# Softmax sums in a graph-network kernel: products with a tile of ones in place of GpSimd's additions

## The chip, the cores and the metric

One core of one Trainium2 chip runs the whole kernel. The metric is the device time of one execution in microseconds (us), the median of several runs.

## What is computed

Four graph layers follow one another on x, of 32 batches with 256 nodes and 512 features; each ends in a residual addition and a layer normalisation over the 512 features. Only the first layer is touched here:

```
q = einsum('c,bcn->bn', wq, x);  k = einsum('c,bcn->bn', wk, x)
scores = q[:, None, :] + k[:, :, None]
scores = where(scores > 0, scores, 0.01 * scores)
att = softmax(scores, axis=-1)                      # 512 x 512 for each batch
agg = einsum('bcn,bmn->bcm', x, att)
out = relu(einsum('oc,bcm->bom', wm, agg) + bm[None, :, None])
x = layernorm(x + out)
```

The layers two and four build a kernel matrix over the 256 nodes from cosine similarities and from Gaussian distances, and layer three is one product with a fixed matrix.

## The kernel before

Everything of a batch stays on the chip: 512 KB are loaded, and 512 KB stored at the end. Two batches are in work at a time, s = 0 and s = 1, each with its own buffers and four of the eight PSUM banks. The order of the work on every engine is written out by hand; the engines are tied by semaphores, counted up by the batch. There are 32 batches: 16 turns of two, the first of which begins in `start` (among the preparation of the weights) and in a first seam, and 15 passes of a loop. A pass has two middle slots and two seam slots. In a seam slot one sequence (s) is in a graph-kernel layer, while the other (r) ends its batch jr and begins its next batch jn with the attention layer. The second seam of a pass ends at the loop's edge.

Numbers are kept in two parts, a high one rounded to the fast format F32R and a low one with the rest; a product of two such numbers is made of three products, high by high, high by low and low by high.

The attention of batch jn is made as four tiles of 128 x 512, indexed by the node n on the partitions (512 of them in four tiles), with m along the row. ScalarE makes the sloped exponentials (`low_slope`, into ATT), VectorE takes the maximum with the other slope (`attention`, line 917), ScalarE rounds to the high half (`split_att`, ATH), VectorE subtracts for the low half (`split_att`, ATL, through the helper on line 809). TensorE's `aggregate` (lines 371 and 375) multiplies: for each tile four products with the high half, then a wait for the low half, then two products with it; all tiles accumulate into banks 3 and 0. The seam places tiles 0 and 1 ahead of the first gram product and tiles 2 and 3 behind it.

The softmax needs the sum over n for every m. GpSimd adds the four ATT tiles into the first (`add_att`, line 1199); ScalarE's third slope tile waits for the first of these additions, since tiles 1 and 2 share a buffer. TensorE's `softmax_sums` (line 384) multiplies the summed tile, in four squares of 128 as the stationary side, with a column of ones, each product in two passes. The sums come out as 128 x 4, m on the partitions. VectorE takes the reciprocal of these 4 columns (line 927) and spreads them over four squares (line 928). TensorE's `sum_rows` flips the squares (through the helper on line 311), so that the row of reciprocals stands on all partitions, ScalarE copies it out of PSUM (`sum_row`), and VectorE multiplies both halves of the aggregate by it (`scale_agg`, line 935). Then follow ScalarE's relu, the residual addition, the statistics, the normalising (line 879), and TensorE's transposes of the new x (line 311 again) at the end of the slot. VectorE's list goes on with `norm_squares` (988), `cosine_start` (972) and `split_xt` (the low half of the transposed x), which the first products of the next slot need; behind the transposes TensorE has four more flips, `norm_rows`.

Of the kernel before, what the change touches and what calls it, by code (L numbers as in the profile page):

```python
# [43 lines left out]
def gnn_stack(nc, x, adj, wq, wk, bm, w1l, w1g, w1v, w1o, gate1, sigma1, bias2,  # L44
# [9 lines left out]
    with ctx:  # L54
# [10 lines left out]
        ident = sbuf("ident", [P, P])  # L65
        ones = sbuf("ones", [P, 1])
        adj_rhs_hi = sbuf("adj_rhs_hi", [P, NT, nodes + 2], F32R)
# [28 lines left out]
        b_col = [sbuf(f"b_col{s}", [P, FT]) for s in range(2)]  # L96
        rsum = [sbuf(f"rsum{s}", [P, FT]) for s in range(2)]
        stats = [sbuf(f"stats{s}", [P, NT, 6]) for s in range(2)]
# [61 lines left out]
        atl_ready = sems("atl_ready")  # L160
        att_sum = sems("att_sum")
        s_done = sems("s_done")
        agg_done = sems("agg_done")
        smat_ready = sems("smat_ready")
        rb_done = sems("rb_done")
        rrow_ready = sems("rrow_ready")
        scaled_ready = sems("scaled_ready")
# [125 lines left out]
        def _(pe):  # L293
# [69 lines left out]
            def aggregate(s, j, tiles, jp=None):  # L363

                if jp is not None:
                    pe.wait_ge(res_ready[s], jp * 8 + 7)
                for t in tiles:
                    pe.wait_ge(ath_ready[s], j * 4 + (t + 1))
                    for o, bank in enumerate((3, 0)):
                        for y in (YTH, YTL):  # L370
                            mm(psum[s][:, bank, :], y[s][:, t, o * P:(o + 1) * P], ATH[s][t],  # L371
                               start=(t == 0 and y is YTH), stop=False)
                    pe.wait_ge(atl_ready[s], j * 4 + (t + 1))
                    for o, bank in enumerate((3, 0)):
                        last = mm(psum[s][:, bank, :], YTH[s][:, t, o * P:(o + 1) * P], ATL[s][t],  # L375
                                  start=False, stop=(t == FT - 1))
                        if t == FT - 1:
                            last.then_inc(agg_done[s], 1)

            def softmax_sums(s, j):  # L380

                pe.wait_ge(att_sum[s], j * 3 + 3)
                for t in range(FT):
                    last = mm(psum[s][:, 2, t:t + 1], ATT[s][0][:, t * P:(t + 1) * P], ones[:],  # L384
                              start=True, stop=True)
                last.then_inc(s_done[s], 1)

            def sum_rows(s, j):

                pe.wait_ge(smat_ready[s], j + 1)  # L390
                for t in range(FT):
                    last = flip(psum[s][:, 1, t * P:(t + 1) * P], squares(M[s][:, 3, :])[:, t, :])
                last.then_inc(rb_done[s], 1)


# [100 lines left out]
            def start():  # L496

                prepare(0)
                pe.wait_ge(adj_prep, 1)
                adj_x(0, 0)  # L500
                prepare(1)
                k_rows(0, 0)
                prepare(2)
                prepare(3)
                prepare(4)
                aggregate(0, 0, (0, 1, 2, 3))
                prepare(5)
                softmax_sums(0, 0)
                sum_rows(0, 0)
                prepare(6)  # L510
                prepare(7)
                transpose_x(0, 0, 0)
# [20 lines left out]
            def seam_slot(s, js, l, r, jr, jn):  # L533
# [23 lines left out]
                if jn is not None:  # L557
                    aggregate(r, jn, (2, 3))
                    softmax_sums(r, jn)
                gram(s, js, l, 0, 1)  # L560
                if jn is not None:
                    sum_rows(r, jn)
                gram(s, js, l, 1, 0)
# [26 lines left out]
        def _(act):  # L590
# [43 lines left out]
            def low_slope(s, j, t):  # L634

                if t == 0:
                    act.wait_ge(cols_exp[s], j + 1)
                    act.wait_ge(rows_exp[s], j * 2 + 1)
                if t == 2:
                    act.wait_ge(att_sum[s], j * 3 + 1)  # L640
                    act.wait_ge(atl_ready[s], j * 4 + 2)
                run(ATT[s][t], M[s][:, 1, :], scale=b_col[s][:, t:t + 1]).then_inc(btmp_ready[s], 1)

            def split_att(s, j, t):
# [3 lines left out]
                run(ATH[s][t], ATT[s][t]).then_inc(ath_ready[s], 1)  # L648

            def sum_row(s, j):  # L650
                act.wait_ge(rb_done[s], j + 1)
                run(M[s][:, 0, :], psum[s][:, 1, :]).then_inc(rrow_ready[s], 1)

# [57 lines left out]
            def start():  # L711
# [14 lines left out]
                prepare(5)  # L726
                sum_row(0, 0)
                relu_rows(0, 0)
# [17 lines left out]
            def seam_slot(s, js, l, r, jr, jn):  # L746
# [20 lines left out]
                if jn is not None:  # L767
                    sum_row(r, jn)
                    relu_rows(r, jn)
# [25 lines left out]
        def _(dve):  # L795
# [23 lines left out]
            nc.vector.memset(minus_half[:], -0.5)  # L819
            nc.vector.memset(ones[:], 1.0)  # L820
            dve.wait_ge(adj_loaded, 16 * 5)
# [101 lines left out]

            def sum_squares(s, j):

                dve.wait_ge(s_done[s], j + 1)
                own(s, j, nc.vector.reciprocal(rsum[s][:], psum[s][:, 2, 0:FT]))
                nc.vector.tensor_copy(squares(M[s][:, 3, :]),
                                      rsum[s][:].unsqueeze(2).to_broadcast([P, FT, P])).then_inc(smat_ready[s], 1)

            def scale_agg(s, j):
                dve.wait_ge(rrow_ready[s], j + 1)
                for o, bank in enumerate((3, 0)):
                    dve.wait_ge(agg_done[s], j * 2 + (o + 1))
                    tt(M[s][:, 1 + o, :], psum[s][:, bank, :], M[s][:, 0, :],
                       ALU.mult).then_inc(scaled_ready[s], 1)
# [107 lines left out]
            def start():  # L1044
# [17 lines left out]
                prepare(5)  # L1062
                sum_squares(0, 0)
                scale_agg(0, 0)
# [33 lines left out]
            def seam_slot(s, js, l, r, jr, jn):  # L1098
# [35 lines left out]
                if jn is not None:  # L1134
                    sum_squares(r, jn)
                    scale_agg(r, jn)
# [44 lines left out]
        def _(pool):  # L1181
# [9 lines left out]

            def add_att(s, j, tiles):

                pool.wait_ge(atl_ready[s], j * 4 + 1)
                for t in tiles:
                    pool.wait_ge(att_ready[s], j * 4 + (t + 1))
                    if t > 1:
                        pool.wait_ge(att_sum[s], j * 3 + (t - 1))
                    nc.gpsimd.tensor_tensor(ATT[s][0], ATT[s][0], ATT[s][t], ALU.add).then_inc(att_sum[s], 1)  # L1199

            def inverse_std(s, j, layer):
# [13 lines left out]
            def seam_slot(s, js, l, r, jr, jn):  # L1215
                if jn is not None:
                    split_x(r, jn)
                if jn is not None:
                    add_att(r, jn, (1,))
                if jr is not None:  # L1220
                    inverse_std(r, jr, 3)
                if jn is not None:
                    add_att(r, jn, (2, 3))
                    inverse_std(r, jn, 0)
                inverse_norm(s, js, l)

            split_x(0, 0)
            add_att(0, 0, (1, 2, 3))
            inverse_std(0, 0, 0)
# [41 lines left out]
```

## Time and profile before

| | |
|---|---|
| median of 3 runs | 2306.62 us (2304.38 to 2306.8) |
| span of the profiled execution | 2302.1 us |
| TensorE products | 2238.5 us busy, 97% of the span |
| TensorE weight loads | 2054.4 us busy, 89% |
| VectorE | 1815.2 us busy, 79% |
| ScalarE | 814.1 us busy, 35% |
| GpSimd | 377.2 us busy, 16% |

The span runs from the first to the last instruction of one profiled execution; the time of a run contains what lies around it as well, and the page gives no time of its own for the profiled execution beside its span. In the views PE is TensorE's products and PEld its weight loads, DVE is VectorE, ACT ScalarE, POOL GpSimd. The ends of products are modelled, and products overlap, so that rates are read from start to start.

### The profile page before, as it was taken

The numbers are of one execution on the slowest core, as the hardware profiler recorded it, in microseconds if no ns is written. First come the engines' busy times: TensorE is split into PE (matmuls) and PEld (weight loads), VectorE is DVE, ScalarE is ACT, GpSimd is POOL, SyncE is SP. The second block draws the span as 40 slices with busy tenths as digits, with TensorE's granted clock in tenths as the row PEclk, the third lists the DMA queues.
The fourth block names the chain that finished last, engine by engine and source line by source line (L and its number), as shares of the span: only waits on it lengthen the run. The fifth ranks groups of instructions, "written<-read, shape, count | busy, mean of one in ns | idle before, by whom it ended". The sixth has DMA issues, their size and how long they took to land.

```text
span 2302.1 us, 39592 instructions
## 1 busy us (share of the span) xinstructions
PE 2238.5 (97%) x15204; PEld 2054.4 (89%) x15204; DVE 1815.2 (79%) x4601; ACT 814.1 (35%) x1513; POOL 377.2 (16%) x326
## 2 busy tenths in 40 slices
PE   7999999999999999999999999999999999999997
PEld 6898898989989899898988989899898998989896
DVE  7678787786878878788787877878788787887875
ACT  5424233342423424233242333424234242342421
POOL 1112021120211112011120211202111021111200
PEclk9999999999999999999999999999999999999998
DMA  5000000010000100000000000100001000000000
GB/s 183 10 1 25 15 10 29 1 38 2 10 29 2 37 1 10 29 10 29 1 23 16 10 29 1 38 2 10 29 1 38 1 11 29 10 29 1 19 1 19
DMA packets 23709, 45.45 MB, mean 20 GB/s; under 512 B 2624, under 2 KB 2880, under 8 KB 23488
## 3 DMA queue, kind: packets, MB, share of 16 engines
q1 hardware_dynamic: 23488, 42.48, 5.4%
q8 instruction: 142, 2.33, 0.4%
q14 instruction: 79, 0.65, 0.1%
HBM read 25.70 MB, written 16.78 MB: 18 GB/s over the span
## 4 chain that ended last, share of the span: by engine, by line
PE 82%; DVE 11%; issue 4%; ACT 1%; DMA 1%; POOL 0%; SPq 0%; DVEq 0%; POOLq 0%; ACTq 0%
PE psum L303 19%; PE psum L441 14%; PE psum L307 10%; PE psum L419 10%; PE psum L425 9%; PE psum L420 9%; PE psum L311 7%; DVE zs L809 5%; DVE full L917 2%; PE psum L375 2%; DVE stats L865 2%; PE psum L371 1%; PE psum L384 1%; ACT vs L592 1%; DVE full L1031 1%
## 5 line engine op out<-in xcount | busy, mean ns | idle before, releaser
L441 PE MATMUL psum<-zs 128*128 128x256 f32 x3072 | 398.5, 284 | 0.0
L441 PEld LDWEIGHTS psum<-zs 128*128 128x128 f32 x3072 | 382.7, 191 | 4.9
L592 ACT ACTIVATE zs<-psum 128x512 fp32r<-128x512 f32 (+1 forms) x456 | 239.3, 533 | 403.9 <-PE psum L425 314.3
L1203 POOL TENSOR_TENSOR rstd<-veps,minus_half 128x2 f32<-128x2 f32 x128 | 102.4, 800 | 1251.7 <-DVE veps L874 1251.7
L809 DVE TENSOR_TENSOR zs<-psum,zs 128x512 fp32r<-128x512 f32 (+1 forms) x456 | 266.6, 610 | 31.8 <-ACT zs L592 31.2
L592 ACT ACTIVATE vs<-psum 128x512 fp32r<-128x512 f32 x128 | 76.7, 599 | 552.0 <-PE psum L307 552.0
L311 PE MATMUL psum<-ident,full 128*128 128x128 f32 x1412 | 195.5, 278 | 48.4 <-issue 30.2
L311 PEld LDWEIGHTS psum<-ident,full 128*128 128x128 f32 x1412 | 164.8, 142 | 67.5 <-issue 38.7
L1199 POOL TENSOR_TENSOR full<-full 128x512 f32<-128x512 f32 x96 | 145.4, 1514 | 440.0 <-DVE zs L809 433.0
L865 DVE BATCH_NORM_STATS2 stats<-full 128x6 f32<-128x512 f32 x256 | 163.4, 680 | 0.0
L1031 DVE SCALAR_TENSOR_TENSOR full<-psum,rdeg,full 128x512 f32<-128x512 f32 x128 | 95.9, 749 | 82.3 <-PE psum L307 82.3
L879 DVE TENSOR_SCALAR full<-full,mv,rstd 128x512 f32<-128x512 f32 x256 | 128.1, 542 | 34.6 <-POOL rstd L1203 34.6
L809 DVE TENSOR_TENSOR zs<-full,vs 128x512 fp32r<-128x512 f32 x128 | 148.9, 1203 | 1.3
L303 PE MATMUL psum<-vs,zs 128*128 128x512 f32 x512 | 140.1, 396 | 0.7 <-ACT zs L592 0.7
L371 PE MATMUL psum<-vs,zs 128*128 128x512 f32 x512 | 139.3, 393 | 0.8 <-ACT vs L592 0.8
L419 PE MATMUL psum<-xs,w0l_hi 128*128 128x256 f32 x512 | 138.5, 301 | 0.3 <-ACT xs L592 0.3
L420 PE MATMUL psum<-xs,w0l_lo 128*128 128x256 f32 x512 | 134.8, 292 | 0.0
L419 PE MATMUL psum<-xs,w1g_hi 128*128 128x256 f32 x512 | 130.6, 288 | 0.0
L419 PE MATMUL psum<-xs,w1l_hi 128*128 128x256 f32 x512 | 130.6, 287 | 0.0
L419 PE MATMUL psum<-xs,w0g_hi 128*128 128x256 f32 x512 | 130.6, 288 | 0.0
L809 DVE TENSOR_TENSOR vs<-psum,vs 128x512 fp32r<-128x512 f32 x128 | 88.0, 687 | 52.4 <-ACT vs L592 52.4
L303 PE MATMUL psum<-w0vo_hi,xs 128*128 128x512 f32 x512 | 129.2, 394 | 0.0
(139 smaller groups left out, 5104.5 us busy)
## 6 DMA issues: line engine op xcount, KB each, us to landing
full<-in_x_dram SPq DMA_DIRECT2D x32, 512.0 KB, 3.6
out_dram<-full SPq DMA_DIRECT2D x32, 512.0 KB, 2.8
full<-in_L_gnn_W_lang_dram SPq DMA_DIRECT2D x2, 1024.0 KB, 5.5
full<-in_L_gnn_W_V_dram SPq DMA_DIRECT2D x2, 1024.0 KB, 7.1
full<-in_L_gnn_W_O_dram SPq DMA_DIRECT2D x2, 1024.0 KB, 5.8
full<-in_L_gnn_W_grav_dram SPq DMA_DIRECT2D x2, 1024.0 KB, 5.5
full<-in_adj_dram SPq DMA_DIRECT2D x1, 256.0 KB, 2.6
bias_row<-in_L_gnn_bias_dram SPq DMA_DIRECT2D x1, 256.0 KB, 7.2
```

Source lines behind the costliest of these rows:

```text
L303: mm(dst, a, b, start=(n == 0), stop=False)
L307: ins = mm(dst, a, b, start=False, stop=(n == len(last) - 1))
L311: return mm(dst, src, ident[:], is_transpose=True, start=True, stop=True)
L371: mm(psum[s][:, bank, :], y[s][:, t, o * P:(o + 1) * P], ATH[s][t], start=(t == 0 and y is YTH), stop=False)
L419: mm(dst, wh[:, d, cols], HTH[s][:, d, :], start=(d == 0), stop=False)
L420: mm(dst, wl[:, d, cols], HTH[s][:, d, :], start=False, stop=False)
L425: last = mm(dst, wh[:, d, cols], HTL[s][:, d, :], start=False, stop=(d == FT - 1))
L441: last = mm(psum[s][:, (3, 1)[kind], n * nodes:(n + 1) * nodes], a, b, start=(i == 0), stop=(i == 3 * FT - 1))
L592: return nc.scalar.activation(dst, src, func, **kw)
L809: return tt(dst, src, plain(hi), ALU.subtract)
L865: ins = nc.vector.bn_stats(stats[s][:, n, :], CUR[s][:, n, :])
L1199: nc.gpsimd.tensor_tensor(ATT[s][0], ATT[s][0], ATT[s][t], ALU.add).then_inc(att_sum[s], 1)
```

## The change

- `ones` becomes a tile of 128 x 128 in the fast format.
- `aggregate` gains two products for each tile, one with ATH and one with ATL, both with the tile of ones as the stationary side. All eight accumulate into bank 2, which then holds the sum over n for every m, the same row on all partitions. The one with the last low half signals `s_done`.
- `softmax_sums`, `sum_rows`, ScalarE's `sum_row` and GpSimd's `add_att` go, with their semaphores; ScalarE's third slope tile no longer waits for GpSimd.
- VectorE's `sum_squares` becomes `invert_sums`: the reciprocal of the whole row of 512 columns, from PSUM into the buffer from which `scale_agg` reads.

```diff
-        ones = sbuf("ones", [P, 1])
+        ones = sbuf("ones", [P, P], F32R)
...
                 for t in tiles:
                     pe.wait_ge(ath_ready[s], j * 4 + (t + 1))
+                    mm(psum[s][:, 2, :], ones[:], ATH[s][t], start=(t == 0), stop=False)
                     for o, bank in enumerate((3, 0)):
                         for y in (YTH, YTL):
...
                     pe.wait_ge(atl_ready[s], j * 4 + (t + 1))
+                    last = mm(psum[s][:, 2, :], ones[:], ATL[s][t], start=False, stop=(t == FT - 1))
+                    if t == FT - 1:
+                        last.then_inc(s_done[s], 1)
...
-            def softmax_sums(s, j):
-
-                pe.wait_ge(att_sum[s], j * 3 + 3)
-                for t in range(FT):
-                    last = mm(psum[s][:, 2, t:t + 1], ATT[s][0][:, t * P:(t + 1) * P], ones[:],
-                              start=True, stop=True)
-                last.then_inc(s_done[s], 1)
-
-            def sum_rows(s, j):
-
-                pe.wait_ge(smat_ready[s], j + 1)
-                for t in range(FT):
-                    last = flip(psum[s][:, 1, t * P:(t + 1) * P], squares(M[s][:, 3, :])[:, t, :])
-                last.then_inc(rb_done[s], 1)
...
-                    act.wait_ge(att_sum[s], j * 3 + 1)
...
-            def sum_row(s, j):
-                act.wait_ge(rb_done[s], j + 1)
-                run(M[s][:, 0, :], psum[s][:, 1, :]).then_inc(rrow_ready[s], 1)
...
-            def sum_squares(s, j):
+            def invert_sums(s, j):
 
                 dve.wait_ge(s_done[s], j + 1)
-                own(s, j, nc.vector.reciprocal(rsum[s][:], psum[s][:, 2, 0:FT]))
-                nc.vector.tensor_copy(squares(M[s][:, 3, :]),
-                                      rsum[s][:].unsqueeze(2).to_broadcast([P, FT, P])).then_inc(smat_ready[s], 1)
+                own(s, j, nc.vector.reciprocal(M[s][:, 0, :], psum[s][:, 2, :]))
...
             def scale_agg(s, j):
-                dve.wait_ge(rrow_ready[s], j + 1)
...
-            def add_att(s, j, tiles):
-
-                pool.wait_ge(atl_ready[s], j * 4 + 1)
-                for t in tiles:
-                    pool.wait_ge(att_ready[s], j * 4 + (t + 1))
-                    if t > 1:
-                        pool.wait_ge(att_sum[s], j * 3 + (t - 1))
-                    nc.gpsimd.tensor_tensor(ATT[s][0], ATT[s][0], ATT[s][t], ALU.add).then_inc(att_sum[s], 1)
```

## Rows read from the trace of the kernel before

**Rows 1.** The page: span, and busy time of each engine (share, instructions).

```profile
span 2302.1 us, 39592 instructions
PE 2238.5 (97%) x15204; PEld 2054.4 (89%) x15204; DVE 1815.2 (79%) x4601; ACT 814.1 (35%) x1513; POOL 377.2 (16%) x326
```

**Rows 2.** Waits: who waited for whom; us in total, times, longest.

```profile
PE psum L311 <- issue: 30.2, 14, 2.4
...
PEld psum L375 <- DVE zs L809: 30.4, 62, 0.9
```

**Rows 3.** Timeline of TensorE, one seam: start us, us from first start to last end.

```profile
1018.49 1.09 PE L371 MATMUL psum<-vs,zs 128*128 128x512 f32 x4
...
1021.23 1.60 PE L441 MATMUL psum<-zs 128*128 128x256 f32 x12
1022.66 1.09 PE L371 MATMUL psum<-vs,zs 128*128 128x512 f32 x4
1023.82 0.73 PE L375 MATMUL psum<-zs 128*128 128x512 f32 x2
...
1025.52 0.73 PE L375 MATMUL psum<-zs 128*128 128x512 f32 x2
1026.08 0.95 PE L384 MATMUL psum<-ones,full 128*128 128x1 f32 x8
1026.89 1.68 PE L441 MATMUL psum<-zs 128*128 128x256 f32 x12
1028.41 0.60 PE L311 MATMUL psum<-ident,full 128*128 128x128 f32 x4
1028.76 3.11 PE L441 MATMUL psum<-zs 128*128 128x256 f32 x24
1031.71 2.00 PE L303 MATMUL psum<-w1vo_hi,xs 128*128 128x512 f32 x8
...
1037.18 1.47 PE L311 MATMUL psum<-ident,full 128*128 128x128 f32 x12
1038.52 0.39 PE L419 MATMUL psum<-xs,w0l_hi 128*128 128x256 f32 x1
```

**Rows 4.** Timeline of VectorE, the same seam.

```profile
1022.09 3.37 DVE L809 TENSOR_TENSOR zs<-full,vs 128x512 fp32r<-128x512 f32 x2
...
1027.07 0.18 DVE L927 RECIPROCAL rsum<-psum 128x4 f32<-128x4 f32 x1
...
1029.76 1.29 DVE L935 TENSOR_TENSOR full<-psum,full 128x512 f32<-128x512 f32 x2 [2.05 <-ACT full L592]
...
1035.54 1.00 DVE L879 TENSOR_SCALAR full<-full,mv,rstd 128x512 f32<-128x512 f32 x2
...
1037.39 0.68 DVE L972 SCALAR_TENSOR_TENSOR full<-psum,adj_off 128x512 f32<-128x512 f32 x1
1038.50 1.29 DVE L809 TENSOR_TENSOR xs<-psum,xs 128x512 fp32r<-128x512 f32 x2 [0.43 <-ACT xs L592]
```

**Rows 5.** Timeline of GpSimd, the same seam: the two additions.

```profile
1021.92 2.99 POOL L1199 TENSOR_TENSOR full<-full 128x512 f32<-128x512 f32 x2
```

**Rows 6.** Single lines of VectorE: count, duration ns min/median/max, starts, forms.

```profile
L846 DVE RECIPROCAL mix<-gate_tmp x2: 165/165/165, 40.8 to 41.3; 128x1 f32<-128x1 f32 x2
L1018 DVE RECIPROCAL rdeg<-degm x64: 177/178/180, 106.2 to 2286.2; 128x4 f32<-128x4 f32 x64
L927 DVE RECIPROCAL rsum<-psum x32: 173/183/184, 48.9 to 2184.2; 128x4 f32<-128x4 f32 x32
L893 DVE COPY qk<-psum x32: 156/166/167, 17.4 to 2165.3; 128x8 f32<-128x8 f32 x32
```

**Rows 7.** Timeline of TensorE, the first seam.

```profile
80.73 1.20 PE L371 MATMUL psum<-vs,zs 128*128 128x512 f32 x4 [0.51 <-ACT vs L592]
...
87.21 0.73 PE L375 MATMUL psum<-zs 128*128 128x512 f32 x2 [0.48 <-DVE zs L809]
...
95.11 1.09 PE L303 MATMUL psum<-w0vo_hi,xs 128*128 128x512 f32 x4
```

More of the change, by code:

```diff
@@ L96, in gnn_stack @@
         b_col = [sbuf(f"b_col{s}", [P, FT]) for s in range(2)]
-        rsum = [sbuf(f"rsum{s}", [P, FT]) for s in range(2)]
         stats = [sbuf(f"stats{s}", [P, NT, 6]) for s in range(2)]
@@ L160, in gnn_stack @@
         atl_ready = sems("atl_ready")
-        att_sum = sems("att_sum")
         s_done = sems("s_done")
         agg_done = sems("agg_done")
-        smat_ready = sems("smat_ready")
-        rb_done = sems("rb_done")
-        rrow_ready = sems("rrow_ready")
         scaled_ready = sems("scaled_ready")
@@ L507, in start @@
                 prepare(5)
-                softmax_sums(0, 0)
-                sum_rows(0, 0)
                 prepare(6)
@@ L558, in seam_slot @@
                     aggregate(r, jn, (2, 3))
-                    softmax_sums(r, jn)
                 gram(s, js, l, 0, 1)
-                if jn is not None:
-                    sum_rows(r, jn)
                 gram(s, js, l, 1, 0)
@@ L726, in start @@
                 prepare(5)
-                sum_row(0, 0)
                 relu_rows(0, 0)
@@ L767, in seam_slot @@
                 if jn is not None:
-                    sum_row(r, jn)
                     relu_rows(r, jn)
@@ L819, in _ @@
             nc.vector.memset(minus_half[:], -0.5)
-            nc.vector.memset(ones[:], 1.0)
+            nc.vector.memset(plain(ones[:]), 1.0)
             dve.wait_ge(adj_loaded, 16 * 5)
@@ L1062, in start @@
                 prepare(5)
-                sum_squares(0, 0)
+                invert_sums(0, 0)
                 scale_agg(0, 0)
@@ L1134, in seam_slot @@
                 if jn is not None:
-                    sum_squares(r, jn)
+                    invert_sums(r, jn)
                     scale_agg(r, jn)
@@ L1217, in seam_slot @@
                     split_x(r, jn)
-                if jn is not None:
-                    add_att(r, jn, (1,))
                 if jr is not None:
@@ L1222, in seam_slot @@
                 if jn is not None:
-                    add_att(r, jn, (2, 3))
                     inverse_std(r, jn, 0)
@@ L1227, in _ @@
             split_x(0, 0)
-            add_att(0, 0, (1, 2, 3))
             inverse_std(0, 0, 0)
```

## Prediction

> **What bounds the kernel now.** I read the page first: TensorE's product unit is busy 97% of 2302.1 us, VectorE 79%, GpSimd 16% [rows 1]. Then the waits, to see what that 3% is: apart from the gaps at the edge of the loop there is one repeated wait, for the low halves of the attention tiles (line 375 on VectorE's line 809), 62 times, two in each of the 31 seams [rows 2]. So the path that sets the end is TensorE's own program order, and an edit counts by what it adds to or takes from that order. Work of the other engines counts only where TensorE catches up with it. Third, the timelines of one seam, engine by engine [rows 3 to 5].
>
> In that seam TensorE is without a visible hole from 1018.49 to 1031.71, 13.22 us: aggregate(0,1), gram, aggregate(2,3), sums, gram, flips, two grams [rows 3]. The reader is to compare the two aggregates. The first takes 2.74 us for 12 products of 512 columns, 0.228 us each. The second, the same 12, takes 3.42 us: its products start late twice, at 1023.82 and 1025.52, which is where VectorE's pair of low halves lands. That pair takes 3.37 us, while GpSimd's two additions run beside it (1021.92, 2.99 us) [rows 4, 5].
>
> **What the change takes from TensorE, for each batch in a seam.** The eight passes of the sums run from 1026.08 to 1026.89, 0.81 us. The four flips take 0.35 us, and the gram ahead of them is 1.52 us long where the same twelve products took 1.43 us before [rows 3], so 0.09 us of turning over goes as well. The 0.68 us of lateness in the second aggregate may go too (below). In all 1.93 us.
>
> **What it adds.** Eight products with the tile of ones, 512 columns each, in the same chain of products. Their form is the aggregate's own, so I cost them at its rate: 8 x 0.228 = 1.83 us. The new stage is 32 x 0.228 = 7.31, two grams of 1.43 and the last pair of 2.95: 13.12 us against 13.22. That is 0.10 us less for each seam: the edit exchanges one TensorE cost for another of nearly the same size. Two sides for the rate: nothing excludes a lower one for a stationary tile that is always the same, but each product carries its own weight load, and in 24 products with 512 columns (1031.71 to 1037.18) the rate is again 0.228 [rows 3]. At 0.25 the loss would be 0.18 us a seam, and the seam 0.08 us longer.
>
> **Is the lateness really gone?** In the new order the first aggregate is 3.65 us long, so the second begins at 1018.49 + 3.65 + 1.43 = 1023.57. It comes to its first wait for a low half after five products, at 1024.71, and to the second after thirteen, at 1026.54. Even at their old times the halves were there by 1023.82 and 1025.52. So the added products themselves fill the wait, with about 0.9 us to spare, whether or not GpSimd's going makes VectorE faster. If it does (3.37 us towards two plain subtractions), VectorE gains some 2 us, for which no TensorE instruction waits.
>
> **GpSimd's additions, ScalarE's copy of the row, its wait for GpSimd, VectorE's copy into squares: nothing.** All of that is covered by TensorE's 13 us. On VectorE the saved time ends in a wait anyway, for the sums, which come only after the last high product with ones. That is the fourteenth of sixteen, starts at 1026.54 and ends about 0.39 us later, so at about 1027.0. The old short reciprocal started at 1027.07 [rows 4]: the new, long one starts at the same time.
>
> **The long reciprocal, the one unknown price.** It turns a row of 512 columns from PSUM, where the old one turned 4. Behind it on VectorE wait the scaling, the residual, the statistics, the normalising, the cosine start and the low half of the transposed x, which the first products of the next slot need. In the old seam scaling began at 1029.76, after the flips and ScalarE's copy: 2.7 us after 1027.0. So up to 2.7 us nothing is later than now. After that there is a little slack: the low half of the transposed x waited until 1038.50 for ScalarE, 0.43 us after VectorE was done with the cosine start (1037.39 + 0.68); TensorE arriving 0.10 us earlier leaves 0.33. So it is free up to 3.0 us, and each further microsecond is a microsecond of TensorE in each of the 15 seams in the middle of the loop. In the 15 seams that end at the loop's edge TensorE already stands for some 2 us at a time for nothing that the profile shows (14 such gaps, 30.2 us, in the row [rows 2]), so less is felt there.
>
> How long is it? The lower end is a plain operation of 512 columns from PSUM, 0.65 us (two take 1.29) [rows 4]. Among short ones, 1 column takes 165 ns and 4 columns 178, so 4.3 ns for a column; taking the 11 ns of spread of the PSUM form on top, at most 8 ns, which gives 0.18 + 508 x 0.008 = 4.25 us as the upper end. The nearest row is the old reciprocal itself, from PSUM: 183 ns for 4 columns where a PSUM copy of 8 columns takes 166 [rows 6]. The 17 ns over 4 columns are 4.25 ns a column beyond a plain operation: 0.65 + 512 x 0.00425 = 2.8 us. I take 2.8, just inside the free 3.0.
>
> The Trainium skill, VectorE: DVE Perf Modes (section Walkthrough: the 8-slice pipeline in each mode), speaks against the change here: it calls reciprocal an iterative divide with a repeat count of 8. If that means eight cycles for an element at the page's 0.96 GHz, 512 columns would take an estimated 4.3 us. By that rule the slow rival below would come true. The short rows (13 ns for 3 more columns, not 25) [rows 6] do not bear it out, but they are short.
>
> **First seam and start.** In the first seam the same stretch takes 95.11 - 80.73 = 14.38 us, because TensorE waits more there (0.48 us for VectorE in one place alone) [rows 7]. At the plain 13.12 us it gives 1.2 us back, since the attention tiles no longer wait for GpSimd. In the start, among the weight loads, the change adds eight products and takes away flips that waited; I cost it at nothing, with 1 us either way.
>
> **Sum.** 30 seams in the loop x 0.10 = 3.0, the first seam 1.2: 4.2 us less. The profiled execution spans 2302.1 us, 4.5 us below the median of the runs (2306.62), and the difference lies outside it; 2306.62 - 4.2 = 2302.4 us. That is 0.18%. About 0.2%, 4.6 us, is what a measurement of this kernel can tell from no change, so the likeliest outcome lies at the edge of it.
>
> **Rivals.**
> *The exchange holds, the reciprocal is a little too long.* At 3.0 to 3.6 us, 0 to 0.6 us in 15 seams: 0 to 9 us back, 2302 to 2311 us.
> *The reciprocal is slow, and the kernel slower.* At 4.25 us it is 1.25 us beyond the free 3.0: 15 x 1.25 = 19 us in the seams inside the loop. In the others the transposes of x catch up with the normalising, which has about 1 us to spare (its first tile ends near 1036.1 and the transposes start at 1037.18 [rows 3, 4]) where it comes 1.55 us later: some 0.5 us x 15 = 8. With the 4.2 us gain: 2306.6 + 27 - 4.2 = 2329 us. For it: no reciprocal here is longer than 4 columns. Against it: the slope.
> *The wait is not filled.* If the low halves slip as much as TensorE does, 0.68 us stays in each seam: 0.58 us longer x 31 = 18 us, 2325 us. Against it: they hang on VectorE and ScalarE, which lose work there.
> *Faster than forecast.* If the reciprocal is near 0.65 us, VectorE runs 2 us ahead, and TensorE's halt at the start of the next slot may shrink: the twelve flips ahead of its first product take 1.34 us, where three times the 0.35 us of four flips is 1.05 [rows 3]. That is up to 0.29 us x 15 = 4 us more, so 2298 us. Against it: that halt is on ScalarE, which follows TensorE's own last products.
> *The change does not relieve VectorE*, because its 3.37 us are not GpSimd's doing: the time stays as forecast, since nothing waits there.
>
> **How the numbers follow.** Forecast (2302.4, its own range 2299 to 2305) 0.50; slightly long reciprocal 0.20; slow reciprocal 0.20; wait not filled 0.03; faster 0.07. Of the forecast some two fifths lie below 2302.0: faster 0.19 + 0.07 + 0.01 = 0.27. Within 0.2%: 0.31 + 0.17 = 0.48. Slower: the rest, 0.25. The range leaves out the faster tail below 2298 and the slow reciprocal above 2322.
>
> **What would show it.** The two aggregates at 3.65 us each with no hole, values starting 13.1 us after the first aggregate; the pair of low halves on VectorE near 1.3 us; the reciprocal's own row against 2.8 us; and scaling at or before its old place in the seam. The prediction is wrong if the products with ones run at another rate than 0.228, or if TensorE shows new waits for VectorE at the transposes or the next slot's first low-half products.

## The result and the profile after

The changed kernel takes 2313.2 us (median of 5 runs, 2310.8 to 2317.61) where the kernel before takes 2306.62 (2304.38 to 2307.18): a ratio of 1.0035, 95% interval 1.0023 to 1.0048. It is slower by some 0.3%, and the interval lies wholly above 1. The profiled execution spans 2309.0 us, 6.9 more than before [rows 1].

The page after; columns as in [rows 1].

```profile
span 2309.0 us, 38988 instructions
PE 2238.9 (97%) x15076; PEld 2060.9 (89%) x15076; DVE 1834.7 (79%) x4569; ACT 795.9 (34%) x1481; POOL 231.3 (10%) x230
```

TensorE's busy time is what it was (2238.9 for 2238.5), so the 6.9 us are time in which it stands. The waits show where it stands.

```profile
PE psum L306 <- issue: 41.4, 14, 3.3
```

Of the two rows shown of before [rows 2], the wait for the low halves is gone altogether, and the gap at the loop's edge, which the profile puts down to nothing but "issue", has grown from 30.2 to 41.4 us, 0.80 us for each of its 14 passes.

TensorE's timeline of the inner seam that [rows 3] shows, after; columns: start us, us from first start to last end, and in brackets the idle time before and what ended it.

```profile
1020.60 0.39 PE L364 MATMUL psum<-vs,ones 128*128 128x512 f32 x1
...
1024.29 1.59 PE L424 MATMUL psum<-zs 128*128 128x256 f32 x12
1025.72 0.39 PE L364 MATMUL psum<-vs,ones 128*128 128x512 f32 x1
...
1029.41 4.48 PE L424 MATMUL psum<-zs 128*128 128x256 f32 x36
1033.73 2.00 PE L298 MATMUL psum<-w1vo_hi,xs 128*128 128x512 f32 x8
...
1039.20 1.84 PE L306 MATMUL psum<-ident,full 128*128 128x128 f32 x12
```

Both aggregates take 3.69 us (1020.60 to 1024.29, 1025.72 to 1029.41), and the stage up to the values 13.13 us, where before it was 13.22. What is new is at its end: the twelve flips take 1.84 us where they took 1.47 [rows 3].

VectorE's timeline of the same seam, after.

```profile
1024.20 1.35 DVE L780 TENSOR_TENSOR zs<-full,vs 128x512 fp32r<-128x512 f32 x2
...
1029.16 3.36 DVE L898 RECIPROCAL full<-psum 128x512 f32<-128x512 f32 x1 [2.08 <-PE psum L370]
1032.64 1.29 DVE L903 TENSOR_TENSOR full<-psum,full 128x512 f32<-128x512 f32 x2
...
1038.39 1.00 DVE L850 TENSOR_SCALAR full<-full,mv,rstd 128x512 f32<-128x512 f32 x2
...
1040.84 1.28 DVE L780 TENSOR_TENSOR xs<-psum,xs 128x512 fp32r<-128x512 f32 x2
```

The single line of the reciprocal, after (count, duration in ns min/median/max, starts, form).

```profile
L898 DVE RECIPROCAL full<-psum x32: 3347/3358/3358, 48.5 to 2191.5; 128x512 f32<-128x512 f32 x32
```

The pair of low halves takes 1.35 us instead of 3.37, as GpSimd no longer works beside it. The 2 us gained end in VectorE's wait for the sums (2.08). The reciprocal begins 8.56 us after the stage began (before: 8.58) and is 3.36 us long. Counted from the stage's start, the scaling comes at 12.04 us, where it came at 11.27 [rows 3, 4]: everything behind it on VectorE is 0.77 us later.

The loop's edge was not shown yet. Here it is in the kernel before, on TensorE's timeline.

```profile
1075.58 1.03 PE L311 MATMUL psum<-ident,full 128*128 128x128 f32 x8
1078.80 1.11 PE L311 MATMUL psum<-ident,full 128*128 128x128 f32 x4 [2.18 <-issue]
```

VectorE's timeline of before, the normalising that these transposes wait for.

```profile
1073.75 1.00 DVE L879 TENSOR_SCALAR full<-full,mv,rstd 128x512 f32<-128x512 f32 x2
```

The same place on TensorE's timeline after the change.

```profile
1077.82 1.03 PE L306 MATMUL psum<-ident,full 128*128 128x128 f32 x8
1082.00 1.11 PE L306 MATMUL psum<-ident,full 128*128 128x128 f32 x4 [3.15 <-issue]
```

And the normalising on VectorE's timeline after the change.

```profile
1076.83 1.00 DVE L850 TENSOR_SCALAR full<-full,mv,rstd 128x512 f32<-128x512 f32 x2
```

The eight transposes are the last work of a pass and wait for the normalised tiles; then comes the loop's branch; the four flips of `norm_rows` are the first work of the next pass. Add start and length of the normalising and take that from the start of the four flips: 1078.80 - 1074.75 = 4.05 us before, 1082.00 - 1077.83 = 4.17 after; over 14 passes a mean of 4.03 before and 3.98 after (3.73 to 4.32 over both). This suggests that the gap does not begin where the products stop. It is counted from the last wait ahead of the branch (the turned loop below shows it), and what TensorE has queued when that wait is released covers part of it: before, the transposes began 0.83 us after the normalising, after 0 us.

**The 6.9 us, from first aggregate product to first aggregate product over the whole trace.** Inner seam to edge seam: 38.40 us became 38.62, 15 x 0.22 = 3.3 (0.10 less in the stage, 0.31 more at the start of the next slot). Edge seam to the next inner one: 101.39 became 101.85, 14 x 0.46 = 6.4. In it the gap is +0.80 and the stage -0.10; the other -0.24 is left over, 3.4 us in all. About half of it is the granted clock, the share of TensorE's full speed that the profile shows as granted; it has two levels, 2.4 and 1.2 GHz. Before, it fell in 8 of these 14 stretches, at a cost of 13.7 us of full-speed time; after, in 5 of them, 11.9 us. Start, first seam and end together: -2.8, of which -1.0 lies between the first seam and the first inner one (99.53 to 98.51).

### The profile page after: what moved, and what is told of

It reads as the page before. It is cut to its first block, busy times and chain, and to the rows that moved or that the text cites. A ratio compares the mean times of both kernels' runs of the same rounds, so it can differ in the third digit from the quotient of the medians.

```text
span 2309.0 us, 38988 instructions
## 1 busy us (share of the span) xinstructions
PE 2238.9 (97%) x15076; PEld 2060.9 (89%) x15076; DVE 1834.7 (79%) x4569; ACT 795.9 (34%) x1481; POOL 231.3 (10%) x230
## 4 chain that ended last, share of the span: by engine, by line
PE 88%; DVE 7%; issue 3%; DMA 0%; ACT 0%; SPq 0%; DVEq 0%; POOLq 0%; POOL 0%; ACTq 0%
PE psum L298 18%; PE psum L424 13%; PE psum L408 11%; PE psum L403 11%; PE psum L402 11%; PE psum L302 9%; PE psum L306 6%; PE psum L367 5%; PE psum L374 2%; DVE full L898 2%; PE psum L370 1%; PE psum L364 1%; DVE stats L836 1%; DVE full L903 1%; DVE full L850 1%
## 5 line engine op out<-in xcount | busy, mean ns | idle before, releaser
L424 PE MATMUL psum<-zs 128*128 128x256 f32 x3072 | 388.7, 283 | 0.0
L306 PE MATMUL psum<-ident,full 128*128 128x128 f32 x1284 | 181.4, 280 | 57.0 <-issue 41.4
L306 PEld LDWEIGHTS psum<-ident,full 128*128 128x128 f32 x1284 | 150.1, 143 | 80.9 <-issue 50.2
L898 DVE RECIPROCAL full<-psum 128x512 f32<-128x512 f32 x32 | 107.4, 3357 | 65.7 <-PE psum L370 65.7
L570 ACT ACTIVATE full<-full,bm_col 128x512 f32<-128x512 f32 x64 | 42.8, 717 | 253.2 <-DVE full L903 253.2
```

Of the source, the lines that this page charges most:

```text
L306: return mm(dst, src, ident[:], is_transpose=True, start=True, stop=True)
L424: last = mm(psum[s][:, (3, 1)[kind], n * nodes:(n + 1) * nodes], a, b, start=(i == 0), stop=(i == 3 * FT - 1))
L570: return nc.scalar.activation(dst, src, func, **kw)
L898: own(s, j, nc.vector.reciprocal(M[s][:, 0, :], psum[s][:, 2, :]))
```

## The experiments

The leading theory (A where an expectation uses letters): VectorE's 0.77 us of lateness counts one for one at the loop's edge, since the wait for the normalising is the last thing in front of the branch; in the inner seams only what is beyond 3.0 us counts. The rivals: the edge's gap is the branch's own and does not follow VectorE; the gap follows VectorE, but by its squares for the flips and not by the wait ahead of the branch (B); the loss is in the inner seams; the gain hoped for needed GpSimd's going, or was lost elsewhere. Ratios are against the kernel before.

**Which seams pay for the reciprocal.** A plain copy takes the reciprocal's place, so that the division is left out: in all seams, in the inner ones alone (s = 0), at the edge alone (s = 1).

```diff
-                own(s, j, nc.vector.reciprocal(M[s][:, 0, :], psum[s][:, 2, :]))
+                own(s, j, nc.vector.tensor_copy(M[s][:, 0, :], psum[s][:, 2, :]))        # e1, all
+                own(s, j, <the copy> if s == 0 else <the reciprocal>)                    # e2, inner
+                own(s, j, <the copy> if s == 1 else <the reciprocal>)                    # e3, edge
```

> The changed kernel with a plain copy of 512 columns from PSUM in place of the long reciprocal (the division is left out, so the attention output is scaled wrongly). The reciprocal took 3.36 us in the changed kernel; a plain operation should take about 0.7, so VectorE is 2.7 us earlier in each seam. Theory: in the 15 inner seams TensorE gets back the 0.3 us that it lost at the next slot's start (-5 us), and at the loop's edge its gap ends 4.0 us after the second normalised tile, so it shrinks by up to 2.7 us each (15 x 2.7 = 40 us, or less if the gap has a floor): 2268 us, at most 2296 if the gap does not go below the 2.2 us of the kernel before. Rival 1, the gap at the edge is the loop's own and hangs on nothing of VectorE's: only the inner 5 us, about 2308 us. Rival 2, the eight products cost more than the stage shows: no better than the kernel before, 2307 us or more.

> The same plain copy in place of the reciprocal, but only for the even batches, whose seam lies inside the loop's pass (division left out there). Theory: the inner slots lose 0.3 us each, the edge stays: 2313 - 5 = 2308 us, gap at the edge unchanged near 2.96 us. Rival 1 (edge independent of VectorE): the same here. A rival in which all of the loss comes from the inner seams: 2306 us or less.

> The same plain copy only for the odd batches, whose seam ends at the loop's edge (division left out there). Theory: the gap at the edge falls by the 2.7 us by which VectorE is earlier, 15 times, or to a floor: 2273 us, at most 2301 if it does not go below 2.2 us; inner slots unchanged at 38.62 us from seam to seam. Rival 1, the gap is the loop's own: 2313 us, gap 2.96 us as now.

In all: 2286.42 us (0.9918, 0.9902 to 0.9935). At the edge alone: 2290.58 (0.9937, 0.992 to 0.9953). In the inner seams alone: 2313.97 (1.0042, 1.0026 to 1.0057). The waits of the one with the edge alone:

```profile
PE psum L306 <- DVE full L991: 24.0, 15, 5.2
PE psum L306 <- issue: 7.9, 14, 0.8
```

Its edge on TensorE's timeline:

```profile
1069.23 1.03 PE L306 MATMUL psum<-ident,full 128*128 128x128 f32 x8
1070.75 0.65 PE L306 MATMUL psum<-ident,full 128*128 128x128 f32 x4 [0.48 <-issue]
```

Nearly the whole gain comes from the edge: with VectorE 2.67 us earlier there, the gap falls from 41.4 to 7.9 us, and the flips still start 4.25 us after the normalising in the mean, though the transposes now start 2.65 us after it. But a wait appears that neither kernel had, for VectorE's matrix of line 991: 24.0 us, of which 5.2 are one wait at the end of the program and 18.8, 1.3 a pass, are new. In the inner seams the copy brings the seam from 38.62 to 38.29 us, 15 x 0.33 = 5.0, close to the 0.31 that the changed kernel loses there. None of it is in the time. The trace has it go between edge and next inner seam, 102.41 us in the mean for 101.85, with the gap as it was (41.0 us) and the mean granted clock at 0.987 for 0.992. The expectation of 2308 us was missed. The clock's record covers the loss: over these 14 stretches it costs 22.2 us of full-speed time here and 11.9 in the changed kernel. Three of this run's five executions show a clock of 0.988, with spans of 2311.6 to 2312.2 us; the changed kernel's one at 0.988 spans 2315.8. So at like clock the copy gains some 4 us, near the 5 of the seams. Why the clock fell more often here stays open.

**GpSimd's part alone.** The additions come back, with ScalarE's wait for them; VectorE waits for them at `invert_sums`, and their sum is not used.

```diff
             def invert_sums(s, j):
                 dve.wait_ge(s_done[s], j + 1)
+                dve.wait_ge(att_sum[s], j * 3 + 3)
...
+                    add_att(r, jn, (2, 3))
```

> The changed kernel with GpSimd's additions of the attention tiles kept, with all their waits, though nothing uses their result. VectorE's pair of low halves should take 3.3 us again instead of 1.35. Theory: the added products with ones fill TensorE's wait for the low halves by themselves, and VectorE's 2 us come out of its 2.08 us of waiting ahead of the reciprocal: 2313 us, within 3. Rival, taking GpSimd's additions away is what ended TensorE's lateness in the second aggregate: the lateness of 0.68 us in each of 31 seams comes back, 2334 us.

> The kernel before without GpSimd's three additions and the waits on them (so the sums are those of the first attention tile alone: three quarters of the sum are left out). Everything else, the 4-column reciprocal and the flips too, as before. Theory: the lateness of 0.68 us in the second aggregate, which was VectorE's low halves running beside GpSimd, goes in each of 31 seams: 2306 - 21 = 2285 us, with VectorE's pair at about 1.35 us and the edge's gap still near 2.2 us. Rival, the lateness comes from VectorE's own order and not from GpSimd: 2306 us.

The changed kernel with the additions: 2310.23 us (1.0021, 1.0012 to 1.0031). VectorE's timeline in its inner seam:

```profile
1026.18 3.37 DVE L782 TENSOR_TENSOR zs<-full,vs 128x512 fp32r<-128x512 f32 x2
```

The pair is at 3.37 us again, the same as before the change, and in the loop's 30 seams the second aggregate takes 3.69 us, as without the additions: the products with ones fill that wait by themselves. The opposite run is the kernel before without its additions, where the sums are made of the first tile alone and three quarters of the sum are left out; ScalarE's wait for the first addition goes with them:

```diff
             def softmax_sums(s, j):
-                pe.wait_ge(att_sum[s], j * 3 + 3)
+                pe.wait_ge(atl_ready[s], j * 4 + 4)
...
-                    add_att(r, jn, (2, 3))
```

As expected, it takes 2283.65 us (0.9901, 0.9885 to 0.9918), with the pair so on VectorE's timeline:

```profile
1011.27 1.36 DVE L807 TENSOR_TENSOR zs<-full,vs 128x512 fp32r<-128x512 f32 x2
```

Its second aggregate takes 2.75 us (3.42 in [rows 3]) and the seam 37.73 for 38.40. Taken one by one, the two subtractions last 1.67 and 1.77 us beside the additions and 0.69 each without. So freeing VectorE of GpSimd's company was worth some 23 us to TensorE, as the kernel before stood; the 0.67 us of the seam in 31 seams make 21 of them. The change took that and paid for it with 1.83 us of products a seam.

**The sums first.** Nothing is left out. In the second aggregate the four products with ones go ahead of all the others:

```diff
+                if first:                          # first = tiles 2 and 3
...
+                    for t in first:
+                        pe.wait_ge(ath_ready[s], j * 4 + (t + 1))
+                        sums(t, ATH)
+                    for t in first:
+                        pe.wait_ge(atl_ready[s], j * 4 + (t + 1))
+                        sums(t, ATL)
+                    for t in first:
+                        one_tile(s, j, t, None)    # the other products
...
```

> The changed kernel with the order in the second aggregate changed: the four products with ones of its two tiles come ahead of the twelve others, so that the sums are ready some 2.3 us earlier, while the same work is done (nothing is left out). VectorE is free for the reciprocal at the end of its own low half of z, about 2.1 us earlier than now. Theory: the reciprocal of 3.36 us then ends about when the aggregate does, VectorE's chain is 2.1 us earlier, the inner slot falls to 38.3 us and the gap at the edge from 2.96 to about 0.9 us: 2288 to 2293 us. Rival, TensorE now waits for the second low half ahead of the products with ones, which come earlier: 0.5 us in each seam given back, 2305 us. Rival, the gap at the edge is not on this chain: 2308 us.

2284.37 us (0.9903, 0.9887 to 0.992): 29 us less than the changed kernel, and some 4 us below the range expected. TensorE's timeline in the inner seam:

```profile
1014.49 0.62 PE L361 MATMUL psum<-vs,ones 128*128 128x512 f32 x2
1014.95 0.62 PE L361 MATMUL psum<-zs,ones 128*128 128x512 f32 x2
```

VectorE's timeline there:

```profile
1015.76 3.35 DVE L920 RECIPROCAL full<-psum 128x512 f32<-128x512 f32 x1
1019.23 1.29 DVE L925 TENSOR_TENSOR full<-psum,full 128x512 f32<-128x512 f32 x2
```

Its rows of the gap and of the matrix:

```profile
PE psum L306 <- DVE full L1012: 21.0, 15, 5.2
PE psum L306 <- issue: 11.7, 14, 1.2
```

The reciprocal is as long as ever and has moved under TensorE's remaining products. The gap is 11.7 us in sum, and the flips still start 3.98 us after the normalising: it is again counted from the normalising. The new wait for VectorE's matrix is here as well (21.0, of which 5.2 at the end).

**The branch moved ahead of the wait.** TensorE's loop is turned: the transposes of sequence 1 move from the end of a pass to the beginning of the next. The order of its products is the same; only where the branch stands differs. ScalarE and VectorE keep their loops.

```diff
-                if jn is not None:
+                if jn is not None and r == 0:
                     transpose_x(r, jn, 0)
...
             with pe.Fori(0, TURNS - 1) as i:
+                transpose_x(1, i, 0)
...
+            transpose_x(1, e, 0)               # behind the loop
```

> The changed kernel with TensorE's loop alone turned by one step: the eight transposes of x that end a pass stand at the start of the next pass instead, so that no wait for VectorE stands between the last products and the branch. The order of TensorE's work is the same, nothing is left out. Theory A: the 4.0 us at the edge run from the moment at which TensorE's sequencer passes its wait for the normalised x, since only then it reaches the branch; with the wait behind the branch they run while the products are still in work and the gap vanishes: 2.96 x 15 = 44 us less at the edge, of which some 1.3 us x 15 come back as a wait for the mixed kernel matrix, as in the run with a plain copy at the edge, and the clock no longer falls: 2282 to 2290 us. Theory B: the gap ends 3.05 us after VectorE's squares for the norm flips, whatever the place of the branch: 2313 us, gap unchanged.

> The kernel before with TensorE's loop turned in the same way, nothing left out. Theory A: its gap of 2.16 us at the edge vanishes too, 15 x 2.16 = 32 us less, some 1.3 us x 15 come back as a wait for the mixed kernel matrix, and the clock no longer falls behind the edge (some 14 us): 2278 to 2290 us. With the turn in both kernels the difference between them should be the inner seams' 0.2 us and the sums alone, below 5 us. Theory B: 2306 us, gap unchanged.

> The kernel with the sums first, and TensorE's loop turned by the eight transposes; nothing is left out. With the sums first the gap at the edge was 0.84 us and a wait of about 1.1 us for the mixed kernel matrix followed it; VectorE itself stands 2.2 us at its own branch, behind the low half of the transposed x. Theory: TensorE's gap goes, but VectorE's branch still stands behind the transposes, so the wait for the matrix grows by the same 0.84 us: 2284 us, within 4. Rival, the gap was TensorE's last cost at the edge: 0.84 x 15 = 13 us less, 2271 us.

The changed kernel turned takes 2294.72 us (0.9947, 0.9931 to 0.9964). TensorE's timeline of it, first the old edge and then the place where it stands now:

```profile
1072.10 1.73 PE L306 MATMUL psum<-ident,full 128*128 128x128 f32 x12
1073.58 0.36 PE L402 MATMUL psum<-xs,w0l_hi 128*128 128x256 f32 x1
...
1081.43 0.66 PE L306 MATMUL psum<-ident,full 128*128 128x128 f32 x4 [1.72 <-DVE full L992]
```

The normalising on VectorE's timeline, and the row of waits for the matrix:

```profile
1071.11 1.00 DVE L852 TENSOR_SCALAR full<-full,mv,rstd 128x512 f32<-128x512 f32 x2
```

```profile
PE psum L306 <- DVE full L992: 29.9, 15, 5.2
```

Transposes and flips now run in one block, and the row of gaps is gone: the gap was the branch behind a wait. The flips start 1.07 us after the normalising where they started 3.98, though VectorE makes its squares where it did; so B falls. But 18.5 us less is under half of the 41.4 us that the gaps held, and 2282 to 2290 us was expected, since the wait for VectorE's matrix has grown to 24.7 us without its end. VectorE's timeline explains it: between `split_xt`, near the end of its pass, and the rows (line 967) of which that matrix (line 992) is made, at the beginning of the next, lies its own branch.

```profile
1076.92 0.76 DVE L967 TENSOR_TENSOR full<-psum,full 128x256 f32<-128x256 f32 x2 [2.08 <-issue]
```

The same turn in the kernel before gives 2306.12 us (1.0001, 0.9991 to 1.001): nothing, against an expectation of 2278 to 2290. Its gaps fall from 30.2 to 7.7 us, and 27.0 us of waiting for the matrix come in. That is 4.5 us more of standing, at a mean granted clock of 0.996 for 0.992; why the higher clock does not show in the time stays open. With the sums first the turned kernel takes 2304.04 (0.9986, 0.9976 to 0.9995), where 2284 was expected: slower than unturned by 19.7 us, though gaps and matrix waits together are 30.3 us for 27.5. Windows of the turned one, around its hole, 1.85 us in this pass (columns: stretch, its length in us; busy PE, PEld, DVE, ACT, POOL; PEclk; DMA share; GB/s):

```profile
1074.00:1082.50 8.50, 6.66 (x55) 6.34 (x53) 5.52 (x19) 3.40 (x7) 0.00 (x0) 1.00 0.01 2
1082.50:1088.00 5.50, 5.50 (x25) 5.04 (x26) 2.80 (x5) 0.60 (x1) 0.00 (x0) 0.69 0.02 4
1088.00:1100.00 12.00, 12.00 (x88) 11.35 (x87) 8.71 (x22) 2.23 (x4) 0.69 (x1) 1.00 0.00 0
```

Windows of the unturned one, the first with its two holes of 1.19 and 0.73 us:

```profile
1068.00:1076.00 8.00, 6.90 (x57) 6.70 (x58) 5.49 (x20) 2.56 (x5) 0.00 (x0) 1.00 0.02 5
1076.00:1086.00 10.00, 10.00 (x75) 9.51 (x74) 7.70 (x17) 2.83 (x5) 0.69 (x1) 1.00 0.01 2
```

Behind the long hole the granted clock is 0.69 over 5.5 us, a loss of 5.50 x 0.31 = 1.7 us; behind the two short ones it stays at 1.00. It fell so in 8 of the 14 passes of the turned one and in none of the unturned one. Over the whole trace it is 0.991 against 0.997, by an estimate 0.006 x 2300 = 14 us of the 19.7 between them. TensorE's timeline of the turned one, ahead of the hole and behind it, shows it in the rate of the products:

```profile
1078.10 0.28 PE L424 MATMUL psum<-xs,w0l_hi 128*128 128x256 f32 x1
1078.22 0.28 PE L425 MATMUL psum<-xs,w0l_lo 128*128 128x256 f32 x1
...
1082.50 0.66 PE L306 MATMUL psum<-ident,full 128*128 128x128 f32 x4 [1.85 <-DVE full L1014]
...
1083.17 0.42 PE L425 MATMUL psum<-xs,w0g_lo 128*128 128x256 f32 x1
1083.39 0.41 PE L424 MATMUL psum<-xs,w0g_hi 128*128 128x256 f32 x1
```

From start to start it is 0.12 us ahead of the hole and 0.22 behind it. In these two traces holes of nearly equal sum are not of equal price.

**All three engines turned.** ScalarE's and VectorE's `split_xt` of sequence 1 move to the beginning of the next pass too, so that VectorE's branch stands ahead of the low half of the transposed x, where it waits for ScalarE in the kernel with the sums first, and no longer right ahead of the rows of the matrix. Nothing is left out.

```diff
-                if jn is not None:
+                if jn is not None and r == 0:
                     split_xt(r, jn, 0)
...
+                split_xt(1, i, 0)                  # first in the loop, on ScalarE and on VectorE
```

> The kernel with the sums first, and the loops of TensorE, ScalarE and VectorE turned alike, so that the transposes of x and the splitting of their result stand at the start of the next pass on all three; nothing is left out. Theory: VectorE passes its branch in the 1.6 us in which it waited for ScalarE ahead of the low half of x, the kernel matrix is ready when TensorE comes to it, and both the gap (0.84 us) and the wait (1.1 us) go in 15 passes, less some 0.2 us at the low half: 2284 - 26 = 2258 us, up to 2265. Rival, the wait for the matrix is its own chain and not VectorE's branch: 2284 us.

> The kernel before with the loops of the three engines turned in the same way, nothing left out. With TensorE's loop alone turned its time stayed, since VectorE's branch took the place of TensorE's. Theory: with VectorE's branch ahead of the low half of x, where it waited 0.62 us for ScalarE, some 1.3 us of VectorE's 2.2 us stay visible at the low half and the rest goes: the gap of 2.16 us comes down to about 1.0 us: 2306 - 17 = 2289 us, 2280 to 2298. Rival: 2306 us.

> The changed kernel with the loops of the three engines turned alike, nothing left out. Here the long reciprocal leaves VectorE no idle time ahead of the low half of x, so its 2.2 us at the branch fall on that half, for which TensorE waits. Theory: no better than with TensorE's loop alone turned (2295 us), the wait moving from the kernel matrix to the low half: 2290 to 2302 us. Rival, the long reciprocal costs nothing once the edge is free of the branch: 2262 us, as with the sums first.

Sums first: **2260.17 us** (0.9793, 0.9777 to 0.981), the fastest of all. The kernel before: 2279.96 (0.9879, 0.9862 to 0.9895), at the lower end of what was expected. The changed kernel: 2289.55 (0.993, 0.9914 to 0.9947), 0.5 us below the range expected. The row of waits for the matrix in the fastest one:

```profile
PE psum L306 <- DVE full L1016: 5.2, 1, 5.2
```

The row of waits that the changed kernel, with all three turned, has in its place:

```profile
PE psum L408 <- DVE xs L784: 18.1, 14, 1.5
```

Its place on TensorE's timeline:

```profile
1072.70 1.10 PE L408 MATMUL psum<-xs,w0l_hi 128*128 128x256 f32 x4 [1.24 <-DVE xs L784]
```

VectorE's low half of the transposed x, on its timeline in the fastest one:

```profile
1057.19 1.29 DVE L806 TENSOR_TENSOR xs<-psum,xs 128x512 fp32r<-128x512 f32 x2 [1.59 <-ACT xs L594]
```

And in the changed kernel with all three turned:

```profile
1071.95 1.29 DVE L784 TENSOR_TENSOR xs<-psum,xs 128x512 fp32r<-128x512 f32 x2 [1.62 <-issue]
```

In the fastest one VectorE waits 1.59 us for ScalarE there, as long as with the sums first and no loop turned, so its branch costs nothing at that place, and of the waits for the matrix only the one at the program's end is left (5.2 us). In the changed kernel VectorE comes late and had no wait there; its branch shows as 1.62 us ahead of the low half, and TensorE meets it there, 1.3 us a pass. So with all three loops turned the change alone costs 2289.55 - 2279.96 = 9.6 us, and with the sums first it gains 2279.96 - 2260.17 = 19.8.

## Why the prediction missed the sign, step by step

- **The exchange on TensorE: right.** 13.12 us forecast for the stage, 13.13 measured, without a hole. In the first seam the stage fell from 14.38 to 13.23 us, 1.15 where 1.2 was forecast.
- **The wait for the low halves is filled by the products themselves: right, and shown** by the run with the additions kept (pair at 3.37 us, no wait). That GpSimd makes VectorE slow was left open and is shown from both sides: 3.37 us with the additions, 1.35 or 1.36 without. The Trainium skill, SBUF — State Buffer (section Who interferes with whom), says that VectorE and GpSimd share one pair of ports under an exclusive lock; these rows agree with that, and in the seam of [rows 4, 5] each of the two subtractions ends 0.55 us after the addition beside it.
- **The reciprocal starts where the old one did: right** (8.56 us after the stage's start, 8.58 before). The product that it waits for is the last low half's with ones, the fourteenth as counted, and not a high half's.
- **Its length: mis-sized.** "I take 2.8" was the step; 3.36 us was measured, inside the bounds of 0.65 and 4.25. (3.36 - 0.17) / 512 is 6.2 ns a column, where the short rows had suggested 4.3. The Trainium skill, VectorE: DVE Perf Modes (section Walkthrough: the 8-slice pipeline in each mode), gives reciprocal a repeat count of 8; the estimate of 4.3 us from it is too long here, and the measurement lies between the two.
- **Free up to 3.0 us in the inner seams: right.** At 3.36 us that step gives 0.36 us a seam; the next slot starts 0.31 later, and the copy there takes 0.33 away.
- **"In the 15 seams that end at the loop's edge TensorE already stands for some 2 us ... so less is felt there": wrong, and the step that decides.** I took the gap for a reserve in which VectorE's lateness disappears. It is the reverse: the gap's end hangs on the normalising (3.98 us behind it, 4.03 before), so that 0.77 us of lateness made 0.80 us of gap, 11.2 us in 14 passes. Shown by the copy at the edge alone, by the sums first, and by the turned loop, in which the gap is gone. The prediction allowed this edge 8 us, and only for the slow reciprocal, by the transposes' spare 1 us. At the forecast 2.8 us the lateness would have been 0.77 - 0.56 = 0.21 us and the edge's cost an estimated 14 x 0.21 = 3 us: it took the longer reciprocal as well. The rival that fits the measured length (3.0 to 3.6 us, chance 0.20) ended at 2311 us and left the edge out too.
- With both steps mended the sum is -4.2 + 15 x 0.36 + 14 x 0.80 = +12.4 us, where +6.6 was measured between the medians and +6.9 between the spans. Of the 5.5 us between 12.4 and 6.9, 0.24 x 14 = 3.4 lie in the stretch behind the edge (1.7 of them the clock), 2.8 - 1.2 = 1.6 in the start, the first seam and the end beyond the 1.2 forecast, and 15 x 0.05 = 0.7 in the inner seams, as far as these round. The prediction put 4.5 us outside the span; the run profiled after the change took 2310.8 us for a span of 2309.0, so 1.8 lie outside, and the rest would be the difference between the median run and the profiled one. Nothing in the sum rests on it.

Open stays why the branch costs TensorE some 4.0 us behind its last wait and VectorE some 2.2. The Trainium skill, Runtime: NRT & Kernel Launch (section Instruction fetch mechanics), says that a taken branch to a target outside the pages at hand makes the engine fetch that page first. No run here shows such a fetch or changes the size of the loop's body. Open too is when the granted clock falls: it fell in 8 of 14 passes before and in 5 of 14 after, where the gap is longer.

## What to carry to other kernels

Issue the product whose result another engine turns over slowly first, not last: the same eight products and the same reciprocal cost 9.6 us in one order and gain 19.8 in the other (all loops turned). A gap that nothing in the profile explains is not slack: find the wait that it is counted from before letting anything be later there, and, on every engine of the chain, move the loop's branch to a place where that engine stands anyway, not behind a wait on which the next work hangs. When one hole is closed, look at once for the wait behind it; here a gap of TensorE's hid VectorE's own.

## What the runs showed of the hardware

- A reciprocal of 128 x 512 from PSUM takes 3.36 us, where a copy of the same shape takes 0.69 (the copy at the edge); 4 columns take 0.18 [rows 6].
- Two subtractions of VectorE take 3.37 us beside GpSimd's additions and 1.35 without them.
- At this loop's edge TensorE's next product comes about 4.0 us after the last wait ahead of the branch is released (means of 4.03, 3.98 and, with the copy at the edge, 4.25). VectorE stands 2.1 to 2.3 us over its own (29.7 to 31.9 us in 14 passes).
- Behind a hole the granted clock can fall from the higher to the lower of its two levels, 2.4 and 1.2 GHz: to a mean of 0.69 over 5.5 us behind one hole of 1.85 us, and so in 8 of 14 passes of that run; it stayed at 1.00 behind holes of 1.19 and 0.73 us that lie 7 us apart, and fell in none of the 14 passes of their run.
